# A first chunk of plain block products in a mixture-of-experts kernel that uses Strassen-Winograd products

### What does this kernel compute?

```python
B, D, H, E, T, HT = (512, 1024, 1024, 8, 4, 512)   # the x that comes in has 2048 rows
expert_out = jax.nn.relu(jnp.einsum('bd,ehd->bhe', x, We))
gate = jax.nn.softmax(jnp.einsum('bd,ted->bet', x, Wg), axis=1)
gated = jnp.einsum('bhe,bet->bht', expert_out, gate)
h1 = jax.nn.relu(jnp.einsum('bht,tkh->bkt', gated, Wt1))
out = jnp.einsum('bkt,tk->bt', h1, Wt2)
```

### Which lines change?

In the first chunk the eight plain block products stand in place of the seven: each of the four weight quarters is a right operand for four row tiles, with the left operands A11, A21, A12 and A22, and the results accumulate in PSUM. VectorE makes all of T1 to T4 in place, after the quarter's low part is made, and they are stored as before. From the second chunk on, GpSimd makes the low parts of four left operands (S1, S2, S4, A22) and VectorE those of three. The first write of a `gated` accumulation is made by ScalarE, as four scaled relu passes from a PSUM bank, in place of a relu by ScalarE and four multiplications by VectorE. The transposes of the first tower tiles move to two earlier steps.

```diff
+A21 = S3
...
+QUARTERS = 4
+OF_W11, OF_W21, OF_W12, OF_W22, OF_T2 = range(5)
+PLACE = {T1: OF_W12, T2: OF_T2, T3: OF_W11, T4: OF_W21}
+LEFT_OF_QUARTER = ((A11, A21), (A12, A22), (A11, A21), (A12, A22))
+
+LEFT_ORDER = ((A11, A21, A12, A22), (S1, S2, A11, S3, A12, A22, S4), tuple(range(7)), tuple(range(7)))
+LOW_BY_POOL = ((), (S1, S2, A22, S4), (S1, S2, S4, A22), (S1, S2, S4, A22))
+LOW_BY_DVE = ((A11, A21, A12, A22), (A11, S3, A12), (A11, A12, S3), (A11, A12, S3))
...
+        def opens(S, k):
+            return S % PAIRS == 0 and k in ((C11, C21) if S < STEPS else (C11, C22))
...
             for s in range(STEPS):
+                last_tiles(s - 1, 0)
+                last_tiles(s - 1, 1)
+                spare_to_dram(s, T1)
+                sp.wait_ge(spare_made, spares(s, T2))
+                sp.wait_ge(low_made, low(operand(s, OF_W22)))
+                if s + 1 < STEPS:
+                    first_load(s + 1, OF_W22)
+                else:
+                    load(FIRST + 3)
+                spare_to_dram(s, T2)
                 last_tiles(s - 1, 2)
                 last_tiles(s - 1, 3)
                 spare_to_dram(s, T3)
                 spare_to_dram(s, T4)
+                for o, j in ((OF_W11, T3), (OF_W21, T4), (OF_W12, T1)):
+                    sp.wait_ge(low_made, low(operand(s, o)))
+                    sp.wait_ge(spare_out[PLACE[j]], spared(s))
+                    if s + 1 < STEPS:
+                        first_load(s + 1, o)
                     else:
...
+            def left_lows(c, j):
+                pool.wait_ge(left_high_made, lefts[c, j])
+                low_part, whole, high_part = left_low_of(c, j)
+                nc.gpsimd.tensor_tensor(low_part, whole, high_part, ALU.subtract).then_inc(left_low_by_pool, 1)
+
+
+            turn_of = {operand(STEPS, T3): [(1, j) for j in LOW_BY_POOL[1]]}
+            for c in range(2, CHUNKS):
+                turn_of[operand(c * STEPS - 1, T4)] = [(c, S1)]
+                turn_of[operand(c * STEPS, W11)] = [(c, S2)]
+                turn_of[operand(c * STEPS, T1)] = [(c, S4), (c, A22)]
+
             for m in range(RIGHTS):
+                for c, j in turn_of.get(m, ()):
+                    left_lows(c, j)
...
+            def open_gated(S, k, h, bank):
+                c, half = S // STEPS, S % STEPS // PAIRS
+                i, e = tile_and_expert(S, k, h)
+                act.wait_ge(chain, (c + 1) * 4)
+                if S:
+                    act.wait_ge(gated_out[i], (c * HALVES + half) * 16)
+                for t in range(TASKS):
+                    last = nc.scalar.activation(gated[:, i, t, :], bank[:, :], ACT.Relu,
+                                                scale=gate[:, i * TASKS + t, e:e + 1])
+                last.then_inc(opened, 1)
...
+            def first_step(S):
+                edge = S == STEPS - 1
+                if S:
+                    right_highs(operand(S, OF_W22))
+                else:
+                    gate_exp(0)
+                for k in order[S]:
+                    if k == C12:
+                        right_highs(operand(S + 1, OF_W11))
+                        right_highs(operand(S + 1, OF_W21))
+                        if edge:
+                            for j in (S1, S2, A11, S3):
+                                left_highs(1, j)
+                        right_highs(operand(S + 1, OF_W12))
+                    if edge and k == C22:
+                        left_highs(1, A12)
+                    for h in range(2):
+                        act.wait_ge(job_done, first_job(S, OF_W21 if k in (C11, C21) else OF_W22,
+                                                        h if k in (C11, C12) else 2 + h))
+                        relu_or_open(S, k, h, first_banks[k][h])
+                if edge:
+                    left_highs(1, A22)
+                    right_highs(operand(S + 1, 3))
+
...
+
+            for S in range(STEPS, ALL_STEPS):
...
-                    act.wait_ge(c11_added, step(S, h))
-                    relu_of(bank_a[h]).then_inc(relu_made, 1)
+                if not opens(S, C11):
+                    for h in range(2):
+                        act.wait_ge(c11_added, step(S, h))
+                        relu_or_open(S, C11, h, bank_a[h])
                 right_highs(at + 1)
                 next_left(S, 1)
-                if S and S % STEPS == 0:
+                if S % STEPS == 0:
                     gate_exp(S // STEPS)
-                copy_p5(S, 0)
-                copy_p5(S, 1)
+                for h in range(2):
+                    if opens(S, C11):
+                        act.wait_ge(c11_added, step(S, h))
+                    copy_p5(S, h)
                 right_highs(at + 2)
+                if opens(S, C11):
+                    for h in range(2):
+                        relu_or_open(S, C11, h, bank_a[h])
                 copy_v(S, 0)
                 copy_v(S, 1)
                 right_highs(at + 3)
-                if S == 0:
-                    gate_exp(0)
...
                 next_left(S, 4)
...
+            def first_quarter(S, o, i, bank):
+                m = operand(S, o)
+                j = LEFT_OF_QUARTER[o][i // 2]
+                rows = slice(i % 2 * P, (i % 2 + 1) * P)
+                if S == 0 and o < 2 and i % 2 == 0:
+                    wait_left_low(pe, 0, j)
+                product(bank, left_high[j][:, :, rows], left_low[j][:, :, rows], m % RING, o in (OF_W11, OF_W12),
+                        pieces_of_right(m) if i == 0 else None).then_inc(job_done, 1)
+
+            def first_step(S):
+                for o in range(QUARTERS):
+                    for i in range(TILES):
+                        k = ((C11, C21) if o < 2 else (C12, C22))[i // 2]
+                        bank = first_banks[k][i % 2]
+                        if o in (OF_W11, OF_W12) and S:
+                            wait_seen(pe, S - 1, k, i % 2)
+                        if S == 0 and o == OF_W12 and i == 2:
+                            pe.wait_ge(shifted_made, 1)
+                        first_quarter(S, o, i, bank)
+                        if S == 0 and o == OF_W21 and i == TILES - 1:
+                            gate_parts(0, bank_b[1])
+                        if S == 0 and o == OF_W12 and i == 0:
+                            gate_logits(0, bank_b[1][0])
...
             def spare_sum(s, j):
...
-                    dve.wait_ge(raw_in[slot(operand(s, T1))], came[s, PLACE[T1]])
...
+                    nc.vector.tensor_tensor(w12, w12, w11, ALU.subtract).then_inc(spare_made, 1)
...
-                    nc.vector.tensor_tensor(here, raw_of(operand(s, W22))[:, :, :], raw_of(operand(s, T1))[:, :, :],
...
                     dve.wait_ge(spare_made, spares(s, T2))
...
+                    nc.vector.tensor_tensor(w11, w11, t2, ALU.subtract).then_inc(spare_made, 1)
+                if j == T4:
+                    dve.wait_ge(low_made, low(operand(s, OF_W21)))
+                    nc.vector.tensor_tensor(w21, w21, t2, ALU.subtract).then_inc(spare_made, 1)
...
+            def first_step(S):
+                edge = S == STEPS - 1
+                for j in SPARE:
+                    spare_sum(S, j)
+                if S == 0:
+                    gate_parts_copied(0, bank_b[1])
+                    softmax(0, bank_b[1][0])
+                for k in order[S]:
+                    if edge and k == C12:
+                        x_sum(1, S1)
+                        x_sum(1, S2)
+                        x_sum(1, S3)
+                    for h in range(2):
+                        weigh(S, k, h, first_banks[k][h])
+                    if edge and k == C12:
+                        left_lows(1, A11)
+                        left_lows(1, S3)
+                if edge:
+                    left_lows(1, A12)
+                    x_sum(1, S4)
+
...
                     weigh(S, C22, h, bank_a[h])
-                if S == ALL_STEPS - 2:
-                    for g in range(RING):
-                        turn(g)
-                if edge:
-                    left_lows(c + 1, S1)
-                    left_lows(c + 1, S2)
+                if ALL_STEPS - 3 <= S < ALL_STEPS - 1:
+                    turn((S - ALL_STEPS + 3) * 2)
+                    turn((S - ALL_STEPS + 3) * 2 + 1)
```

More of the change, by code:

```diff
@@ L154, in operand, with pieces @@
         def operand(S, j):
-            return S * PRODUCTS + j
-        def slot(m):
+            return S * QUARTERS + j if S < STEPS else FIRST + (S - STEPS) * PRODUCTS + j
+        def pieces(m):
             if m < FIRST:
[L159 to L175, removed]
@@ L176, in mmoe_kernel @@
-        for m in range(FIRST, RIGHTS):
+                return 2
+            return 2 if m < EXPERT_RIGHTS and (m - FIRST) // PRODUCTS % STEPS == STEPS - 1 else 1
+        came, heads = {}, [0]
+        loads = [0] * RING
+        for m in range(RIGHTS):
             loads[m % RING] += 16 if m < EXPERT_RIGHTS else P // B * 16
             came[m] = loads[m % RING]
```

(147 more changed lines are left out.)

237 lines of the change are left out of this document (95 added, 142 removed).

### What does the profiler show before the change?

How to read it: one execution, slowest core, us unless ns; L and a number is a source line. 1 busy time by engine, 2 the same in 40 slices (tenths; PEclk the granted TensorE clock), 3 DMA queues, 4 the chain that set the end, 5 groups by cost and what they waited for, 6 DMA issues and landing times.

```text
span 1749.5 us, 18734 instructions
## 1 busy us (share of the span) xinstructions
PE 1625.9 (93%) x7104; PEld 1341.3 (77%) x7104; DVE 1285.5 (73%) x1634; ACT 774.2 (44%) x849; POOL 1158.4 (66%) x254
## 2 busy tenths in 40 slices
PE   5888899975999999969999996999999989999999
PEld 4677777754888888858888885888888878888887
DVE  6788888899665697966766979665667968757551
ACT  4444444433455555545555564455555513222220
POOL 6799999984688889758888885788888610202000
PEclk8999999987999999989999998999999999999999
DMA  6445665544556855465577555557855885333320
GB/s 243 171 190 193 233 248 192 193 168 181 182 190 244 289 189 202 173 205 191 196 255 276 187 195 196 189 190 233 321 194 198 196 228 145 97 97 97 97 73 1
DMA packets 112969, 329.59 MB, mean 188 GB/s; under 512 B 9200, under 2 KB 76912, under 8 KB 77424
## 3 DMA queue, kind: packets, MB, share of 16 engines
q1 hardware_dynamic: 112880, 328.40, 55.1%
HBM read 261.23 MB, written 67.14 MB: 188 GB/s over the span
## 4 chain that ended last, share of the span: by engine, by line
PE 68%; POOL 15%; DVE 9%; issue 5%; DMA 1%; ACT 1%; SPq 1%; DVEq 0%; POOLq 0%; ACTq 0%
POOL right_low L411 13%; PE bank_b L547 13%; PE bank_b L551 12%; PE bank_b L549 12%; PE bank_e L547 6%; PE bank_e L551 6%; PE bank_e L549 6%; PE bank_a L551 4%; PE bank_a L549 4%; PE bank_a L547 4%; DVE gated L771 3%; DVE left_low L712 3%; POOL raw L407 2%; POOL x_raw L407 1%; DVE x_raw L708 1%
## 5 line engine op out<-in xcount | busy, mean ns | idle before, releaser
L411 POOL TENSOR_TENSOR right_low<-raw,right_high 128x2048 fp32r<-128x2048 f32 (+1 forms) x216 | 997.1, 4630 | 413.5 <-ACT right_high L435 413.3
L547 PE MATMUL bank_b<-right_high,left_high 128*128 128x512 f32 x1280 | 509.2, 398 | 62.5 <-POOL right_low L411 36.5
L549 PE MATMUL bank_b<-right_low,left_high 128*128 128x512 f32 x1280 | 506.4, 396 | 0.0
L551 PE MATMUL bank_b<-right_high,left_low 128*128 128x512 f32 x1280 | 505.7, 395 | 0.0
L435 ACT ACTIVATE right_high<-raw 128x2048 fp32r<-128x2048 f32 (+1 forms) x216 | 402.0, 1865 | 124.5 <-PE bank_e L551 57.6
L547 PEld LDWEIGHTS bank_b<-right_high,left_high 128*128 128x128 f32 x1280 | 246.0, 192 | 118.8 <-ACT term L458 41.0
L549 PEld LDWEIGHTS bank_b<-right_low,left_high 128*128 128x128 f32 x1280 | 246.0, 192 | 51.4
L551 PEld LDWEIGHTS bank_b<-right_high,left_low 128*128 128x128 f32 x1280 | 245.2, 192 | 52.0
L771 DVE SCALAR_TENSOR_TENSOR gated<-bank_a,gate,gated 128x512 f32<-128x512 f32 x384 | 257.0, 743 | 9.4 <-ACT bank_a L461 8.9
L547 PE MATMUL bank_e<-right_high,left_high 128*128 128x512 f32 x640 | 250.9, 392 | 7.3 <-POOL right_low L411 7.3
L549 PE MATMUL bank_e<-right_low,left_high 128*128 128x512 f32 x640 | 250.2, 391 | 0.0
(11 more groups left out here) (67 smaller groups left out, 1519.6 us busy)
## 6 DMA issues: line engine op xcount, KB each, us to landing
raw<-spare SPq DMA_DIRECT2D x96, 1024.0 KB, 4.8
raw<-we SPq DMA_DIRECT2D x90, 1024.0 KB, 5.1
blocks<-gated SPq DMA_DIRECT2D x32, 1024.0 KB, 8.9
x_raw<-blocks SPq DMA_DIRECT2D x256, 128.0 KB, 2.7
spare<-raw SPq DMA_DIRECT2D x19, 1024.0 KB, 4.8
spare<-x_raw SPq DMA_DIRECT2D x13, 1024.0 KB, 4.8
x_raw<-we SPq DMA_DIRECT2D x12, 1024.0 KB, 7.3
raw<-wt SPq DMA_DIRECT2D x32, 256.0 KB, 4.9
```

What stands on the lines that cost most here:

```text
L411: nc.gpsimd.tensor_tensor(right_low[b][:, k, :], raw_of(m)[:, k, :], right_high[b][:, k, :].bitcast(F32), ALU.subtract).then_inc(low_made, 1)
L547: nc.tensor.matmul(bank[:, :], lhs_high[:, k, :], right_high[b][:, k, :], start=opens and k == 0, stop=False, skip_group_check=not opens)
L549: nc.tensor.matmul(bank[:, :], lhs_high[:, k, :], right_low[b][:, k, :], start=False, stop=False, skip_group_check=not opens)
L551: last = nc.tensor.matmul(bank[:, :], lhs_low[:, k, :], right_high[b][:, k, :], start=False, stop=k == KQ - 1, skip_group_check=not opens)
```

### How long did it take before?

| What | us |
|---|---|
| time, median of 3 | 1751.51 (1750.49 to 1751.93) |
| the profiled execution's own time | 1751.24 |
| span of the profiled execution | 1749.5 |
| TensorE busy | 1625.9 (93%) |
| VectorE busy | 1285.5 (73%) |
| GpSimd busy | 1158.4 (66%) |
| ScalarE busy | 774.2 (44%) |
| share of the chain that ended last: TensorE, GpSimd, VectorE | 68%, 15%, 9% |

### What was predicted before the run?

GpSimd paced the first chunk; after the change TensorE should be its limit. 1751.5 - 43 - 27 + 14 - 3 = 1692 us, predicted as 1690 us, between 1662 and 1722.

### What happened to the run time?

The edit saved 1.7% of the run time.

The changed kernel takes 1721.05 us, median of 4 runs (1719.65 to 1723.23), against 1751.13 us of the kernel before on the same chip: a ratio of 0.9829, 95% interval 0.9812 to 0.9846, about 30 us or 1.7% faster. The forecast was 1690 us.

The account below looks back on a forecast made before the run.

Parts of the forecast that it names:

- The first chunk and its edge: First chunk up to chunk 1's gate products: TensorE replaces GpSimd as limit, gate products start near 388 us, 43 us less.
- The openings on ScalarE: Six accumulation-opening steps after the first chunk: eight scaled passes bring V about 2.4 us late, 14 us slower in all.
- The two later edges: Last two chunk edges: GpSimd makes A22 and S4, most of TensorE's remaining 31.5 us of waits goes; 27 us allowed.
- The last stage: Last stage: earlier transposes may gain 5 us, half of which is counted, entered as 3 us less in the sum.
- The way named to a slower kernel: First-chunk steps wait for the sums' store and reload, 55 us each: 1782 us in all; chance of slower 0.05.

### Why was the prediction half right?

**The first chunk and its edge, -43 us, by TensorE in place of GpSimd as the limit: right.** This is the main cause of the measured gain. With only the first chunk and its edge changed the kernel took 1706.1 us against 1751.7, 45.6 us less; in the trace of the whole change the first product after the second chunk's gate logits starts 42.5 us earlier (442.38 to 399.90). A step of 192 products (matmuls) was forecast at 43.7 us and takes 43.5, with TensorE busy 43.00 of 43.00 us in the steps and GpSimd down from 40.7 to about 20 us. Two details were off and cancelled out in the sum, which is luck. The eight steps end at 365.9 us, where about 370 was forecast: the steady steps give only 8.6 us, but the first step 16.2 us, since 15.3 us of waits behind its first product went, and the lower clock with them (a mean of 0.89 before, 1.00 after). And the wait that follows was longer and elsewhere. The forecast had 7 us for S4's low part; TensorE waits 8.3 us for the low part of the second chunk's first left operand (A11) and 1.9 us more before the second block product, and the gate products start at 391.1 us, not 388. VectorE makes A11's low part behind a weighing of 5.4 us. That weighing waited for ScalarE's relu, which stood behind splits of right and left operands, and the right operands' loads had waited for the store of T3 and T4. This order was not tried another way.

That GpSimd alone had paced the first chunk was too simple. Cutting its T4 sum out of the kernel before gained 25.9 us, and three of four steps stopped at about 42.5 us, with VectorE busy 39 us of them and TensorE waiting for the copies V between the seven products. Eight plain products need 24 matmuls more, but no copies or additions between them, and in the changed kernel TensorE does not wait once between its first product and the end of the eighth step. That the missing copies are the reason, beside GpSimd's lighter load, is argued and was not tested alone.

**The openings on ScalarE, +14 us: the mechanism right, the size wrong.** ScalarE's scaled passes, which open each accumulation, were forecast to bring the copy V (a PSUM bank that must be copied out before TensorE's fifth block product) 2.4 us late in six steps; it is 2.2 us late in six steps (13.3 us). But behind four of the six waits TensorE fell to its lower clock, with seven or eight products 0.43 us apart instead of 0.2275, and these places cost 4.1 us each; the other two cost 2.5. That makes 21.6 us. Put on VectorE again, the openings gave back 21 us; left on ScalarE but moved behind the copies V, 22.6 us. The term should have been priced as the idle time and the slow stretch that can follow it.

**The two later edges, -27 us: this is the step that failed most.** The forecast took the 31.5 us of waits for low parts as gained once GpSimd shared them. Undoing the sharing in the changed kernel cost 12.7 us, not 27. The waits for low parts did go, but the same first step of the chunk found the next things late. The gate logits wait 3.8 and 5.3 us for a copy into a `gated` tile, whose store stood in the transfer queue behind a load, which waited for T1's low part, which GpSimd made after the extra left low parts. With that store ahead of the load the kernel took 1703.2 us, 18 us less, and the wait was 0.4 us. The first product of the chunk waits 2.3 us more for W11's low part, behind S2's on GpSimd. The balance of the trace agrees: from the second chunk's logits to the eighth tower product the kernel loses 11.5 us; the openings cost 21.6 there and the longer wait in the towers 3.0, so the two edges together gave back 13.1 us.

**The last stage, -3 us: wrong in sign.** The forecast counted half of 5 us for earlier transposes of tower tiles, a figure with no row behind it. The first seven tower products do not wait; the eighth waited 5.9 us before and 8.9 us after. Only the first two transposes moved to an earlier step. The sixth and the seventh stand, in the last step, each behind a weighing by VectorE (5.4 us) that they stood ahead of before. The seventh transpose now ends 19.1 us before the seventh tower product does, where it was 21.9, and the way from it to the eighth product (a split on ScalarE, a right operand's two parts, a load that waits for them, then the stores and the load of the eighth tile) is as long as before, 28.0 against 27.8 us. So the later transpose accounts for the 3 us, by the trace; putting it back was not tried. With the stores ahead of the load in the queue the same way took 25.6 us and the wait was 6.5.

Together the misses are about 14 us at the edges, 8 us at the openings and 6 us at the end: 28 us, where the measured time is 29 us above the sum of the terms, 1692 us, which the forecast rounded to 1690. The way named to a slower kernel, steps that wait for the store and reload of the sums, did not come about in the steps 2 to 7; it shows only at the end of the eighth, in the 8.3 us. The mended order on ScalarE and the mended order of the stores each gave about 20 us; the two together were not run.

### What carries over to other kernels?

When a wait disappears, ask what would have been waited for next at the same place: follow the next two or three operands through every queue they stand in, transfer queues too, where a store behind a load inherits the load's wait. Work moved to an engine with time to spare still belongs behind whatever that engine makes for the critical one; here the order of two lines on ScalarE was worth 22.6 us, and its load nothing that the runs could tell (1698.4 us with the openings behind the copies, 1699.8 with them on VectorE). Price an idle stretch of TensorE with the slow stretch that can follow: 2.2 us cost 4.1 at four places of six and 2.5 at the other two.

### What did the runs show of the hardware that was not expected?

A small operation of VectorE took as long as a large one of GpSimd. In the kernel with the stores ahead of the load in the transfer queue, VectorE multiplies the gates (128 x 128 elements, two inputs in SBUF) while GpSimd makes four right low parts without a gap. Timelines of VectorE and of GpSimd in that kernel (start us, us, what):

```profile
723.38 0.25 DVE L769 RECIPROCAL inv<-total 128x16 f32<-128x16 f32 x1
723.67 4.60 DVE L771 TENSOR_TENSOR gate<-expd,inv 128x128 f32<-128x128 f32 x1
```

```profile
714.35 18.34 POOL L435 TENSOR_TENSOR right_low<-raw,right_high 128x2048 fp32r<-128x2048 f32 x4
```

The same operation took 0.29 us in the changed kernel's third chunk, at 729.28 us, where GpSimd ran nothing from 729.07 to 735.30. GpSimd's four operations, 4.6 us each, change over near 723.5 and 728.1 us (18.34 us in four equal shares), and VectorE's ends at 728.27: that looks like being held for one whole operation of GpSimd. It fits the longest wait for V in that run, 3.2 us instead of 2.2, since the opening needs these gates. By the Trainium skill's page "SBUF — State Buffer", section "SBUF: two separate sides", a VectorE operation with two SBUF inputs and a GpSimd operation that reads SBUF contend for a shared pair of ports, which the one that starts first holds as an exclusive lock for its whole instruction. The two durations, 4.60 and 0.29 us, agree with that.
